# A two-layer decoder: the last convolution tile in two column parts, two clamps left out, three products in one piece

**Trace summary.** The page is one execution under the profiler, slowest core; times in us unless marked ns, Lnnn a source line. Parts: engine busy times, 40 slices in busy tenths (PEclk is TensorE's granted clock), DMA queues, the critical chain, the costliest instruction groups (busy, mean ns, idle before and its releaser), DMA issues.

```text
span 228.0 us, 8529 instructions; the slowest of 8 cores (225.3 to 228.0 us)
## 1 busy us (share of the span) xinstructions
PE 210.4 (92%) x3586; PEld 150.0 (66%) x3586; DVE 149.8 (66%) x415; ACT 131.9 (58%) x257; POOL 121.3 (53%) x169
## 2 busy tenths in 40 slices
PE   8799999999999999999999998979999997988882
PEld 5466667777777767687767666776768665675441
DVE  4254767779887868875876466876694439466370
ACT  2543567777766679766755547753576058550331
POOL 8378898888888988987634011234610177021000
PEclk9999999999999999999999999999999999999997
DMA  5444544545352000000000000000000000000000
GB/s 93 150 150 111 171 112 139 149 113 166 89 146 60 4 6 0 4 3 3 3 6 3 3 3 3 3 0 0 3 4 4 0 0 3 0 3 0 0 0 26
DMA packets 3350, 9.89 MB, mean 43 GB/s; under 512 B 368, under 2 KB 880, under 8 KB 3312
## 3 DMA queue, kind: packets, MB, share of 16 engines
q1 hardware_dynamic: 3312, 9.34, 14.4%
HBM read 9.21 MB, written 0.13 MB: 41 GB/s over the span
## 4 chain that ended last, share of the span: by engine, by line
PE 40%; DVE 16%; POOL 15%; issue 14%; ACT 8%; DMA 4%; POOLq 0%; SPq 0%; ACTq 0%; DVEq 0%
PE psO L1824 6%; POOL kx L2017 5%; PE psT L1769 3%; PE psS L1760 3%; PE psV L340 3%; PE psS L340 3%; POOL qx L2028 3%; POOL in_rstd L1523 3%; PE psK L340 3%; DMA w_A<-weights_A 2%; PE psK L333 2%; DMA x<-x_tiles 2%; ACT kT L1949 2%; PE psO L447 2%; ACT xn L1538 2%
## 5 line engine op out<-in xcount | busy, mean ns | idle before, releaser
L1585 DVE TENSOR_REDUCE maxes<-psS 128x16 f32<-128x1024 f32 x32 | 39.0, 1218 | 17.3 <-PE psS L1760 17.3
L1760 PE MATMUL psS<-kx,qT 32*64 32x256 f32 x512 | 35.4, 388 | 0.2 <-POOL kx L2017 0.2
L2017 POOL TENSOR_TENSOR kx<-kT,w_A 128x1024 f32<-128x1024 f32 x15 | 28.4, 1893 | 11.8 <-ACT kT L1949 11.8
L1769 PE MATMUL psT<-qx,kT 32*64 32x256 f32 x512 | 33.6, 375 | 0.0
L2028 POOL TENSOR_TENSOR qx<-qT,w_A 128x1024 f32<-128x1024 f32 x16 | 30.3, 1893 | 2.4 <-PE psT L1769 2.4
L1538 ACT ACTIVATE xn<-x,in_shift,in_rstd 128x128 f32<-128x128 f32 x32 | 14.0, 485 | 16.8 <-POOL in_shift L1531 12.5
L1957 ACT ACTIVATE shifted<-psT 128x1024 f32<-128x1024 f32 x16 | 16.3, 1022 | 11.1 <-PE psT L1769 11.0
L1957 ACT ACTIVATE probs<-psT 128x1024 f32<-128x1024 f32 x16 | 16.4, 1022 | 10.4 <-PE psT L1769 10.2
L1769 PEld LDWEIGHTS psT<-qx,kT 32*64 32x64 f32 x512 | 20.0, 131 | 3.0
L333 PE MATMUL psK<-ones 128*128 128x256 bf16 x138 | 18.1, 273 | 2.6 <-DVE esums L801 1.7
L1824 PEld LDWEIGHTS psO<-vbd,probs 128*64 128x64 f32 x512 | 16.2, 138 | 5.5 <-issue 5.5
(11 more groups left out here) (337 smaller groups left out, 455.9 us busy)
## 6 DMA issues: line engine op xcount, KB each, us to landing
w_D<-weights_D SPq DMA_DIRECT2D x4, 477.5 KB, 3.5
w_F<-weights_F SPq DMA_DIRECT2D x3, 512.0 KB, 3.7
context<-ctx_T SPq DMA_DIRECT2D x2, 512.0 KB, 3.9
w_D<-weights_D SPq DMA_DIRECT2D x2, 477.0 KB, 3.7
w_C<-weights_C SPq DMA_DIRECT2D x2, 418.5 KB, 3.5
x<-x_tiles SPq DMA_DIRECT2D x1, 768.0 KB, 4.3
w_C<-weights_C SPq DMA_DIRECT2D x1, 419.0 KB, 3.5
w_A<-weights_A SPq DMA_DIRECT2D x1, 329.0 KB, 5.3
```

The lines of the kernel that those rows point to most:

```text
L1585: nc.vector.tensor_reduce(maxes[:, k % 2, 2 * half:2 * half + 2, 0:2 * HG], psSS[:, :].rearrange("p (g r m) -> p g r m", g=2, m=S), AX.X, ...
L1760: last = nc.tensor.matmul(psS[g % 2][o:o + 64, (b // 2) * 256:(b // 2) * 256 + 256], qT4[rows_of(g), k % 4, batch(b)], kx2[rows_of(g), k % ...
L1769: last = nc.tensor.matmul(psT[g % 2][64 * e:64 * e + 64, n * 256:n * 256 + 256], kT4[rows_of(g), k % 4, batch(b)], qx2[rows_of(g), k % 2, ...
L2017: nc.gpsimd.tensor_tensor(kx2[:, k % 2, :, :], bc(kT4[:, k % 4, :], 1, HG), bc(w("headmask"), 2, TOK), ALU.mult).then_inc(t.kx.sem, 1)
```

**Starting point.**

- time, median of 3: 230.16 us (229.74 to 230.79)
- profiled execution, its own time: 229.81 us
- its span, slowest core: 228.0 us (cores 225.3 to 228.0)
- TensorE matmul busy: 210.4 us, 92%
- VectorE, ScalarE, GpSimd busy: 149.8, 131.9, 121.3 us
- last residual on VectorE: starts 224.08, takes 0.35 us

**Task.**

```python
def act_quant(x):
    scale = 127.0 / jnp.clip(jnp.max(jnp.abs(x), axis=-1, keepdims=True), 1e-05)
    return jnp.clip(jnp.round(x * scale), -128, 127) / scale
...
h = bit_linear(x, w1)                      # D 128 -> HID 512
h = depthwise_conv1d(h.transpose(0, 2, 1), conv_w, conv_b).transpose(0, 2, 1)
h = jax.nn.silu(h)
return bit_linear(h, w2)                   # 512 -> 128, both inputs quantised
```

**Patch.** The second tile of the convolution is computed and carried on as two parts of 256 columns, each with a PSUM bank of its own; the row maximum is put together from the two. Both clamps after rounding go. The transposes of the first tile move ahead of the fillers and their number and place change. In the output projections (`pe_out`, `pipe_out`) and in the pipeline's value projection one matmul takes the place of each halved one.

```diff
@@ pe_out, and the same in pipe_out and pipe_value_projection
-                last = halved_matmul(o, headsT[:, t * P:(t + 1) * P], w(a.pack + "_wo"))
+                last = nc.tensor.matmul(o, headsT[:, t * P:(t + 1) * P], w(a.pack + "_wo"), start=True, stop=True)
...
@@ dve_quantise
-            then(nc.vector.tensor_scalar(xi[:], xi[:], ROUND + 127.0, ROUND - 128.0, ALU.min, ALU.max))
...
+        lastconv = (psS[1][:, 0:HID // 2], psQ[:, 0:HID // 2])
+        lastT = (psT[1][:, 0:HID // 2], psK[:, 0:HID // 2])
...
+            for half in range(2):
+                for k in range(3):
+                    last = halved_matmul(lastconv[half], xs[:, k, P:2 * P], taps[:, k, half_hidden(half)], start=False, stop=(k == 2))
+                last.then_inc(f.h_ps.sem, 1)
...
+            for half in range(2):
+                act.wait_ge(f.h_ps.sem, f.h_ps.at(half + 2))
+                nc.scalar.activation(hs[:, 1, half_hidden(half)], lastconv[half], ACT.Silu).then_inc(f.silu.sem, 1)
...
-            nc.vector.tensor_scalar(hr[:, t, :], hr[:, t, :], ROUND + 127.0, ROUND - 128.0, ALU.min, ALU.max).then_inc(f.hi.sem, 1)
...
+        def dve_quantise_last(dve):
+
+            m, r = hmax[:, 1:2], hinv[:, 1:2]
+            dve.wait_ge(f.silu.sem, f.silu.at(2))
+            nc.vector.tensor_reduce(lastmax[:, 0:1], hs[:, 1, half_hidden(0)], AX.X, ALU.max, apply_absolute_value=True).then_inc(f.hstep.sem, 1)
+            dve.wait_ge(f.hstep.sem, f.hstep.at(4))
+            nc.vector.tensor_scalar(lastmax[:, 2:3], lastmax[:, 0:1], 1e-5, None, ALU.max).then_inc(f.hstep.sem, 1)
+            dve.wait_ge(f.silu.sem, f.silu.at(3))
+            nc.vector.tensor_reduce(lastmax[:, 1:2], hs[:, 1, half_hidden(1)], AX.X, ALU.max, apply_absolute_value=True).then_inc(f.lastmax.sem, 1)
+            dve.wait_ge(f.hstep.sem, f.hstep.at(5))
+            dve.wait_ge(f.lastmax.sem, f.lastmax.at(1))
+            nc.vector.tensor_scalar(m, lastmax[:, 1:2], lastmax[:, 2:3], 1.0 / 127.0, ALU.max, ALU.mult).then_inc(f.hstep.sem, 1)
+            dve.wait_ge(f.hstep.sem, f.hstep.at(6))
+            dve_scale_hidden(dve, 1)
+            for half in range(2):
+                nc.vector.tensor_scalar(hr[:, 1, half_hidden(half)], hs[:, 1, half_hidden(half)], r, ROUND, ALU.mult, ALU.add).then_inc(f.hi.sem, 1)
+            nc.vector.tensor_scalar(outstep[:, 1:2], m, wmean[:, 1:2], None, ALU.mult).then_inc(f.outstep.sem, 1)
+
+        def pe_last_hidden_transposes(pe):
+
+            for half in range(2):
+                pe.wait_ge(f.hi.sem, f.hi.at(2 + half))
+                for n in range(2):
+                    k = 2 * half + n
+                    last = nc.tensor.transpose(lastT[half][:, n * P:(n + 1) * P], hr[:, 1, k * P:(k + 1) * P], ident)
+                last.then_inc(f.hT_ps.sem, 1)
...
             for k in range(HC):
+                pe.wait_ge(f.hT.sem, f.hT.at(1 if t == 0 else 2 + k // 2))
                 last = nc.tensor.matmul(psV[:, t * D:(t + 1) * D], hT[:, t, k * P:(k + 1) * P], w2q[:, k * D:(k + 1) * D],
                                         start=(k == 0), stop=(k == HC - 1))
...
+            for half in range(2):
+                act.wait_ge(f.hT_ps.sem, f.hT_ps.at(2 + half))
+                nc.scalar.activation(hT[:, 1, half_hidden(half)], lastT[half], ACT.Identity, bias=minus_round[:]).then_inc(f.hT.sem, 1)
...
@@ convolved_pe
-            for t in range(2):
-                pe_conv(pe, t)
-            keep_clock(pe, 6)
-            for t in range(2):
-                pe_second(pe, t)
+            pe_conv(pe)
+            pe_hidden_transposes(pe)
+            keep_clock(pe, 7, psO)
+            pe_second(pe, 0)
+            keep_clock(pe, 3, psO)
+            pe_last_hidden_transposes(pe)
+            keep_clock(pe, 3, psO)
+            pe_second(pe, 1)
```

More of the change, by code:

```diff
@@ L246, in build @@
         hinv = sb("hinv", [P, 2])
+        lastmax = sb("lastmax", [P, 3])
         outstep = sb("outstep", [P, 2])
@@ L1121, in pe_conv_bias, with half_hidden, pe_conv @@
             pe.wait_ge(E2.s.pT_odd.sem, E2.s.pT_odd.at(2))
-            nc.tensor.matmul(psS[t][:, :], ident[:, 0:1].broadcast_to([P, P]), w("F_cb"), start=True, stop=False)
-        def pe_conv(pe, t):
+            if t == 0:
+                nc.tensor.matmul(psS[0][:, :], ident[:, 0:1].broadcast_to([P, P]), w("F_cb"), start=True, stop=False)
+                return
+            for half in range(2):
+                nc.tensor.matmul(lastconv[half], ident[:, 0:1].broadcast_to([P, P]), w("F_cb")[:, half_hidden(half)], start=True, stop=False)
+        lastconv = (psS[1][:, 0:HID // 2], psQ[:, 0:HID // 2])
+        lastT = (psT[1][:, 0:HID // 2], psK[:, 0:HID // 2])
+        def half_hidden(half):
+            return slice(HID // 2 * half, HID // 2 * (half + 1))
+        def pe_conv(pe):
             for k in range(3):
@@ L1128, in pe_conv @@
                 pe.wait_ge(f.weights.sem, f.weights.at(k + 1))
-                last = halved_matmul(psS[t][:, :], xs[:, k, t * P:(t + 1) * P], taps[:, k, :], start=False, stop=(k == 2))
+                last = halved_matmul(psS[0][:, :], xs[:, k, 0:P], taps[:, k, :], start=False, stop=(k == 2))
             last.then_inc(f.h_ps.sem, 1)
-        def act_silu(act, t):
-            act.wait_ge(f.h_ps.sem, f.h_ps.at(t + 1))
-            nc.scalar.activation(hs[:, t, :], psS[t][:, :], ACT.Silu).then_inc(f.silu.sem, 1)
@@ L1137, in dve_quantise_hidden @@
-        def dve_quantise_hidden(dve, t):
-            n = t + 1
-            m, r = hmax[:, t:t + 1], hinv[:, t:t + 1]
-            dve.wait_ge(f.silu.sem, f.silu.at(n))
-            nc.vector.tensor_reduce(m, hs[:, t, :], AX.X, ALU.max, apply_absolute_value=True).then_inc(f.hstep.sem, 1)
-            wait(dve, f.hstep, 3 * n - 2)
-            nc.vector.tensor_scalar(m, m, 1e-5, 1.0 / 127.0, ALU.max, ALU.mult).then_inc(f.hstep.sem, 1)
[L1145 to L1149, removed]
-            nc.vector.tensor_scalar(hr[:, t, :], hr[:, t, :], ROUND + 127.0, ROUND - 128.0, ALU.min, ALU.max).then_inc(f.hi.sem, 1)
-            nc.vector.tensor_scalar(outstep[:, t:t + 1], m, wmean[:, 1:2], None, ALU.mult).then_inc(f.outstep.sem, 1)
+            for half in range(2):
+                for k in range(3):
+                    last = halved_matmul(lastconv[half], xs[:, k, P:2 * P], taps[:, k, half_hidden(half)], start=False, stop=(k == 2))
+                last.then_inc(f.h_ps.sem, 1)
@@ new lines, in act_silu, with dve_scale_hidden @@
+        def act_silu(act):
+            act.wait_ge(f.h_ps.sem, f.h_ps.at(1))
+            nc.scalar.activation(hs[:, 0, :], psS[0][:, :], ACT.Silu).then_inc(f.silu.sem, 1)
+            for half in range(2):
+                act.wait_ge(f.h_ps.sem, f.h_ps.at(half + 2))
+                nc.scalar.activation(hs[:, 1, half_hidden(half)], lastconv[half], ACT.Silu).then_inc(f.silu.sem, 1)
+        def dve_scale_hidden(dve, t):
+            m, r = hmax[:, t:t + 1], hinv[:, t:t + 1]
+            nc.vector.reciprocal(r, m).then_inc(f.hstep.sem, 1)
+            dve.wait_ge(f.hstep.sem, f.hstep.at((3, 7)[t]))
@@ new lines, in dve_quantise_first @@
+        def dve_quantise_first(dve):
+            m, r = hmax[:, 0:1], hinv[:, 0:1]
+            dve.wait_ge(f.silu.sem, f.silu.at(1))
+            nc.vector.tensor_reduce(m, hs[:, 0, :], AX.X, ALU.max, apply_absolute_value=True).then_inc(f.hstep.sem, 1)
+            dve.wait_ge(f.hstep.sem, f.hstep.at(1))
+            nc.vector.tensor_scalar(m, m, 1e-5, 1.0 / 127.0, ALU.max, ALU.mult).then_inc(f.hstep.sem, 1)
+            dve.wait_ge(f.hstep.sem, f.hstep.at(2))
+            dve_scale_hidden(dve, 0)
+            nc.vector.tensor_scalar(hr[:, 0, :], hs[:, 0, :], r, ROUND, ALU.mult, ALU.add).then_inc(f.hi.sem, 1)
+            nc.vector.tensor_scalar(outstep[:, 0:1], m, wmean[:, 1:2], None, ALU.mult).then_inc(f.outstep.sem, 1)
@@ new lines, in pe_hidden_transposes @@
+        def pe_hidden_transposes(pe):
+            pe.wait_ge(f.hi.sem, f.hi.at(1))
+            for k in range(HC):
+                last = nc.tensor.transpose(psT[0][:, k * P:(k + 1) * P], hr[:, 0, k * P:(k + 1) * P], ident)
+            last.then_inc(f.hT_ps.sem, 1)
[5 more added lines that the diff above has]
+                    last = nc.tensor.transpose(lastT[half][:, n * P:(n + 1) * P], hr[:, 1, k * P:(k + 1) * P], ident)
+                last.then_inc(f.hT_ps.sem, 1)
@@ L1153, in pe_second @@
         def pe_second(pe, t):
-            n = t + 1
-            pe.wait_ge(f.hi.sem, f.hi.at(n))
+            pe.wait_ge(f.wstep.sem, f.wstep.at(5))
+            wait(pe, f.res, t)
             for k in range(HC):
[L1158 to L1163, removed]
@@ L1164, in pe_second @@
-            for k in range(HC):
+                pe.wait_ge(f.hT.sem, f.hT.at(1 if t == 0 else 2 + k // 2))
                 last = nc.tensor.matmul(psV[:, t * D:(t + 1) * D], hT[:, t, k * P:(k + 1) * P], w2q[:, k * D:(k + 1) * D],
@@ L1167, in pe_second, with act_hiddenT @@
             last.then_inc(f.out_ps.sem, 1)
```

(19 more changed lines are left out.)

**Estimate beforehand.** The last stage's gapless chain of waits was taken to set the end. Tail 0.8 us net, 1.1 us with the first clamp, plus 0.1 to 0.2 us from whole products, gave 228.9 us, range 227.9 to 229.8.

**Effect.** The edit saved 0.61% of the run time.

| | before | after |
|---|---|---|
| time, median of 7 runs | 230.16 us (229.21 to 231.59) | 228.81 us (227.85 to 229.35) |
| ratio, 95% interval | 1 | 0.9939 [0.9911, 0.9967] |
| profiled execution, its own time | 229.81 us | 228.81 us |
| its span, slowest core | 228.0 us | 227.0 us |
| TensorE matmul busy, records | 210.4 us, x3586 | 212.5 us, x3495 |

The kernel is 1.35 us faster by the medians. A few executions fall into a slower state of the chip and are left out of all medians and ratios: none here, and 3 of the 31 of the kernel before in the session of the experiments, whose other 28 have a median of 230.59 us.

What follows compares the result with a forecast made beforehand.

Steps and rivals of the forecast that it cites:

- The clamp of the tokens: Last stage, chain before the convolution: dropping this clamp saves 0.33 us, a step of 0.30 and 0.03 of issue.
- The tail behind the convolution: Last stage, second tile from silu to residual: column parts and no clamp save 0.8 us net.
- a busy TensorE: Last stage: in-order transposes, fillers and a product keep TensorE from being free until about 0.4 us after the rounding.
- a second eviction: Last stage: two evictions of about 0.47 us replace one of 0.70; with the last product halved, about 0.1 handed back.
- the 0.27 in the sum: Last stage, second tile's row maximum: half costs 0.43 us or less instead of about 0.7.
- I count 0.1 to 0.2 us in all: 26 product pairs, mostly in the loop: whole 128-column products instead of two 64-column halves gain 0.1 to 0.2 us.
- The feared other way: Whole products: full weight load shows once per pair, 26 times about 0.1 us; kernel ends at 231.5 us; slower 0.07.

**Why the prediction was right, and the steps that were not.**

The time forecast was 228.9 us, and 228.81 us was measured. The main cause of the gain is the last stage: on each of eight cores the stretch from the last attention's reciprocal to the last residual fell from 19.07 to 17.79 us, 1.28 us. Run by run, with the parts of the change taken alone or together, it took:

| kernel | last stage | stretch before it |
|---|---|---|
| before | 19.07 | 78.92 |
| clamps left out alone | 18.28 (-0.79) | 78.94 |
| second tile in column parts alone | 18.74 (-0.33) | 78.92 |
| both, products in halves | 17.74 (-1.33) | 78.93 |
| products whole alone | 19.12 (+0.05) | 79.17 (+0.25) |
| the whole change | 17.79 (-1.28) | 79.18 (+0.25) |

(Microseconds, typical core; one to three cores of some executions took 1.4 to 1.6 us more in the last column.)

- **The clamp of the tokens: 0.33 us forecast, 0.33 measured** (from the first residual of the last attention to the convolution's first matmul, 5.49 to 5.16 us). A step on an unbroken chain is worth its time and the issue gap ahead of it.
- **The tail behind the convolution: 0.8 forecast, 1.00 measured.** The mechanism was right as to what is given back: half a silu, half a maximum, half a rounding and the clamp. I had priced that at 1.1 us up to the transposes, of which 0.3 would be handed back by a busy TensorE and by a second eviction. On every core the transposes' input was ready 0.94 us earlier: 0.21 from the silu, 0.13 from the maximum and 0.60 from rounding and clamp. The maximum gives less than the 0.27 in the sum, because the two halves have to be put together first. And nothing was handed back: from there to the residual it took 1.85 us instead of 1.93. I counted TensorE free about 0.4 us after the first rounding; its weight load started 0.10 us after it. The two evictions of 0.47 us overlap by 0.10.
- **Column parts and clamps help each other.** Alone they bring 0.33 and 0.79 us, together 1.33, which is 0.21 more. With the parts, VectorE works on half of the second tile right behind the first tile, so part of the first tile's clamp is on the path too: with the clamps kept, the maximum of the last half started 0.24 us later than its input allowed. Taking that clamp out pays only there. With the clamps kept the column parts moved the whole kernel by nothing that can be measured (ratio 0.9995, 0.996 to 1.003).
- **The step that failed is "I count 0.1 to 0.2 us in all" for the whole products.** The forecast was a gain; they cost 0.30 us: 0.25 in the middle and 0.05 in the last stage, the same on all eight cores when they were changed alone. I had priced four whole matmuls at 0.52 us from a group of 20 (0.13 each), against 0.61 for the same work in halves. At 0.09 each the 26 pairs would have given 2.3 us, and the cut to 0.1 or 0.2 rested on no row. Measured, the two products of a value projection are busy for 5.7/8 = 0.71 us whole and 4.9/8 = 0.61 us in halves. The difference is the first one. Behind halved products, and in the two places where TensorE had idled, a whole one loads its weights only when its turn has come, and its first matmul lasts 377 ns; later ones, and those behind another whole product, last 275. A halved product behind halved ones loads its weights ahead and lasts 273. The Trainium skill, page "TensorE: Matmul & The Clock Gate", section "LDWEIGHTS (loading the stationary operand)", puts a load at its columns divided by 1.2 in ns, which makes an estimate of 107 ns for 128 columns and 53 for 64. The trace does not agree: these f32 loads took 190 and 137 ns, and the measurement decides.
- **Why the pipeline hides it.** 16 value projections and most output projections lie in the pipeline, whose length stayed at 105.2 to 106.2 us. In the chain there, the value projection went from 0.44 to 0.64 us and the maximum's transpose right behind it, a whole product, from 0.16 to 0.06: 0.10 more in all. The output projection, where it stands behind a whole product as six of the eight do, went from 0.59 to 0.45 and the router's halved product behind it from 0.18 or 0.30 to 0.34: 0.02 more or 0.10 less. By these sums the cost lies in the change from one form to the other, and in the pipeline the whole form mostly moves it; no run changed one kind of product alone, so this is read from the traces and not tested. Where another engine waits for the product itself, nothing gives the time back: behind halved matmuls the last output projection took 0.66 us whole and 0.46 halved, and the residual waited for it.
- **What the cut stretches add up to.** 1.28 - 0.25 = 1.03 us, where the medians differ by 1.35. The ratio's interval, 0.9911 to 0.9967, is 0.8 to 2.0 us of 230.16 and holds both. The rest is not settled. Part of it is what the slowest core carries besides. In the session of the experiments only 103 of the 224 core spans of the kernel before had a mean granted clock of 0.999 or more, against 66 of 80 for the change with halved products, 50 of 80 for the whole products alone, and 45 of 56 for the change in its own session. Among such cores the mean spans mostly lie nearer to the cut stretches than the medians do: 226.36 us before, 224.96 with the change and halved products (-1.40), 225.57 with the clamps out alone (-0.79), 226.73 (+0.37) with the whole products alone, whose median fell, and 225.08 with the change (-1.28). With the column parts alone they do not (226.31, -0.05). Why the kernel before had more cores with a lower clock stays open. So the time came nearer to the forecast than its terms did, since the tail's 0.2 us too little and the products' 0.4 to 0.5 us too much stand against each other and against that rest.

The feared other way was one weight load shown in each of the 26 pairs, for 2.6 us. The load does show, in 20 of the 26 pairs (first matmul 377 ns instead of 275), but the 2.6 us did not come, and by the traces the halved form had paid at its own changes of form (first matmul behind a whole product 323 ns instead of 273): with the products made whole alone the ratio was 0.9974 (0.9943 to 1.0004).

**What to carry to other kernels.**

On a chain without gaps a short step is worth its duration and its issue gap. Splitting a tile to overlap its steps can put the work of the tile ahead of it, on the same engine, on the path; here that made the clamps worth 0.21 us more. A view that follows TensorE's queue shows fillers on the chain that decide nothing: look at how long after its input a step starts (0.05 us here where it was released by it). And a product that is followed by another engine's wait is to be priced by its own end and by the form of the product ahead of it, not by the pitch inside a long burst. For effects of a few tenths of a microsecond in eight-core runs, compare fixed stretches on all cores ahead of the total: the last stage agreed within 0.03 us over the cores of each run, while the median of the same kernel moved by 0.4 us between sessions (230.16 and 230.59).

**What the runs showed of the hardware.**

- The four cores with a long end in the first profile of the kernel before moved one more 16 KB instruction packet behind the last residual. This is the DMA view of core 0 from 220 us to the end, with its queues and the store:

```profile
q8 instruction: 1, 0.02, 0.8%
...
out_tiles<-x SPq DMA_DIRECT2D x2, 64.0 KB, 2.4
```

On a core without that packet the same stores landed 1.5 to 1.6 us after issue and the span ended 1.0 to 1.6 us earlier. The packet came in one profile of this kernel and not in the other, so it was not tied to its code alone. With the column parts alone it came on four cores, and in the five profiles of the other kernels on none. What triggers it stays open.

- The clock fell on single cores while TensorE was fully busy. Core 1 of the kernel after, stretches of 4 us; us, busy us of each engine, then the granted clock as a share of 2.4 GHz:

```profile
130.00:134.00 4.00, 4.00 (x51) 2.19 (x50) 1.42 (x8) 0.25 (x1) 0.92 (x2) 0.72 0.01 4
134.00:138.00 4.00, 4.00 (x86) 2.70 (x84) 3.10 (x6) 2.06 (x4) 0.00 (x0) 1.00 0.00 0
```

A share of 0.72 mixes the two levels of 1.2 and 2.4 GHz. That core took 80.68 us for the stretch that the other seven did in 79.15 to 79.19, and with that 1.5 us it was the slowest of the execution. Such falls came in kernels with and without the change.

- What a product costs depends on the form of the one ahead of it too. A whole f32 product behind halved ones, the pipeline's last output projection, started its first weight load 0.39 to 0.40 us after its input was ready, on all eight cores; the same product in halves 0.08 us after it. The first started its first matmul 0.31 us after the matmul ahead of it, the second 0.21.
